# Attention outputs turned in 32x32 blocks on VectorE instead of by TensorE transposes

### What does this kernel compute?

```python
# x, ctx: (4, 512, 256) f32; 16 heads of 16; scale = 16 ** -0.5
def _L0_xattn_ref(x, mem, W_kv, W_q, W_proj, b_proj):
    kv = (mem @ W_kv).reshape(B, Nkv, 2, HEADS, HEAD_DIM)
    k = kv[:, :, 0].transpose(0, 2, 1, 3)
    v = kv[:, :, 1].transpose(0, 2, 1, 3)
    q = (x @ W_q).reshape(B, Nq, HEADS, HEAD_DIM).transpose(0, 2, 1, 3)
    attn = jax.nn.softmax(jnp.einsum('bhqd,bhkd->bhqk', q, k) * SCALE, axis=-1)
    out = jnp.einsum('bhqk,bhkd->bhqd', attn, v)
    out = out.transpose(0, 2, 1, 3).reshape(B, Nq, C)
    return out @ W_proj + b_proj

x = x + tanh(g_xattn[0]) * _L0_xattn_ref(_layernorm(x), ctx_1024, ...)
x = x + tanh(g_ffn[0]) * _L0_ffn_ref(_layernorm(x), ...)   # 8 experts, top 2, and a shared one
```

### Which lines change?

- `take_out`: VectorE transposes the bank of a unit's output (128x512) into SBUF in 32x32 blocks. In place of ScalarE's copy and four TensorE transposes. In each block of 32 columns, queries are then on the partitions, and 16 values, then the sums, lie along the free axis.
- `invert_sums`, `put_beside`: reciprocal of 128x16 sums, and the product of 128x256 values, written into one half of every 32-wide group of `beside`; two units share it.
- `turn_back`: after each second unit VectorE transposes `beside` (128x512) in 32x32 blocks into `attnT`, which is W_proj's operand as it stands; the rows of W_proj are put in the matching order on the host. The two transposes and the copy of each tile ahead of its projection are gone.
- These four stand at the beginning of VectorE's slot, between the maxima; VectorE's loop over the slots is written out. The projections of the last slot stand at other places, and VectorE's order after the last slot is another.

```diff
...
 
 K_RUNS = ((0, 1, 2), (0,), (0, 1))
 Q_RUNS = ((0, 1), (0, 1, 2), (0,))
-PROJECT_AT = ((3, 4, 6, 8, 12, 14), (0, 2, 4, 6, 12, 14))
+PROJECT_AT = ((3, 4, 6, 8, 12, 14), (0, 2, 4, 6, 8, 10))
 assert sum(map(len, PROJECT_AT)) == NT - TB
 
 QK_ORDER = [(a, b) for b in range(B) for a in (1, 0)]
...
             "p (s h n) -> p s h n", s=4, h=HG)
         v_unit = unit_region[:, 4 * HG * T:unit_words].rearrange("p (s k c) -> p s k c", s=4, k=TB)
 
-        attnT = xnT[:, :, N - T:N].rearrange("p c (s n) -> p s c n", s=TB)
+        attnT = rows[:, :, :].rearrange("p (b c r) n -> p b c (r n)", b=B, c=DC)
         used = [0]
 
         def work(words, pattern, **sizes):
...
         nm_res = sb("nm_res", [HG * TB, P])
         nm_parts = sb("nm_parts", [HG * TB, 3, P], BF16)
         o_sb = sb("o_sb", [P, 2, T])
-        logitsT = o_sb[:, UNITS % 2, :]
-        rinv = sb("rinv", [P, TB, HG])
+        turned_o, beside = o_sb[:, 0, :], o_sb[:, 1, :]
+        logitsT = turned_o
+        rinv = sb("rinv", [P, T // VW])
         empty = sb("empty", [P, 2, D])
         ones_bf = sb("ones_bf", [P, P], BF16)
         before = sb("before", [P, P], BF16)
...
                 act.wait_ge(nmT_ps, u + 1)
                 nc.scalar.copy(nmT[:, :], bank(7)[0:HG * TB, 0:P]).then_inc(nmT_sb, 1)
 
-            def copy_out(u, s):
-                act.wait_ge(pv_done, u * TB + TB)
-                nc.scalar.copy(o_sb[:, s, :], bank(6)).then_inc(o_done, 1)
-
             def exp_slot(u, g, first=False, more_max=True):
                 for k in range(TB * HG):
                     kt = k // HG
...
                         act.wait_ge(pv_done, u * TB + kt - 1)
                     act.wait_ge(score_ps, u * TB * HG + k + 1)
                     nc.scalar.activation(probs[:, k % 8, :], bank(4 + k % 2), ACT.Exp).then_inc(exp_done, 1)
-                    if k == 3 and not first:
-                        copy_out(u - 1, (g + 1) % 2)
                     if k == 5 and more_max:
                         copy_max(u + 1)
 
...
                     last = nc.scalar.copy(xnT[:, c, b * T:(b + 1) * T], rowsT_bank(b, c))
                 last.then_inc(rowsT_sb, 1)
 
-            for q in range(2):
-                act.wait_ge(atT_ps, NT - TB + 2 * q + 2)
-                nc.scalar.copy(attnT[:, 2 * q:2 * q + 2, :, :], bank(6 + q).rearrange("p (t c n) -> p t c n", t=2, c=DC)
-                               ).then_inc(atT_sb, 2)
             copy_rowsT(0)
-            std_of(2, B + 3)
             copy_rowsT(1)
             std_of(3, B + 4)
             copy_rowsT(2)
...
             nc.vector.tensor_scalar(bias_sb[:, :], bias_sb[:, :], tanh_g[:, 0:1], None, ALU.mult
                                     ).then_inc(bias_done, 1)
 
-            def normalise(u, b, g):
-                dve.wait_ge(oT_ps, u + 1)
-                o4 = bank(7).rearrange("p (t h w) -> p t h w", t=TB, h=HG)
-                nc.vector.reciprocal(rinv[:, :, :], o4[:, :, :, HD]).then_inc(rinv_done, 1)
+            def take_out(u):
+                dve.wait_ge(pv_done, u * TB + TB)
+                nc.vector.transpose(turned_o, bank(6)).then_inc(o_done, 1)
+
+            def invert_sums(u):
+                dve.wait_ge(o_done, u + 1)
+                nc.vector.reciprocal(rinv[:, :], turned_o.rearrange("p (k w) -> p k w", w=VW)[:, :, HD]).then_inc(rinv_done, 1)
+
+            def put_beside(u):
                 dve.wait_ge(rinv_done, u + 1)
-                dst = rows[:, bass.ds(b * TB, TB), g * HG * HD:(g + 1) * HG * HD].rearrange(
-                    "p t (h w) -> p t h w", h=HG)
-                nc.vector.tensor_tensor(dst, o4[:, :, :, 0:HD],
-                                        rinv[:, :, :].unsqueeze(3).to_broadcast([P, TB, HG, HD]), ALU.mult
-                                        ).then_inc(attn_rows, 1)
+                at = u % 2 * HD
+                nc.vector.tensor_tensor(beside.rearrange("p (k w) -> p k w", w=VW)[:, :, at:at + HD],
+                                        turned_o.rearrange("p (k w) -> p k w", w=VW)[:, :, 0:HD],
+                                        rinv[:, :].unsqueeze(2).to_broadcast([P, T // VW, HD]), ALU.mult
+                                        ).then_inc(beside_done, 1)
+
+            def turn_back(u):
+                dve.wait_ge(beside_done, u + 1)
+                nc.vector.transpose(attnT[:, u // NG, u % NG // 2, :], beside
+                                    ).then_inc(attn_done, 1)
 
             for p in range(8):
                 max_pair(2, p, 0)
 
-            def dve_slot(u, bu, gu, s, more_max):
-                for p in range(8):
-                    if more_max:
-                        max_pair(u + 2, p, s)
-                    if p == 5:
-                        normalise(u - 1, bu, gu)
-
-            with dve.Fori(0, B - 1) as b:
-                for r in range(1, NG + 1):
-                    dve_slot(b * NG + r, b, r - 1, r % 2, True)
-            dve_slot(UNITS - 3, B - 1, NG - 4, (UNITS - 3) % 2, True)
-
+            def dve_slot(u):
+                take_out(u - 1)
+                max_pair(u + 2, 0, u % 2)
+                invert_sums(u - 1)
+                max_pair(u + 2, 1, u % 2)
+                put_beside(u - 1)
+                for p in range(2, 8):
+                    max_pair(u + 2, p, u % 2)
+                    if p == 2 and u % 2 == 0:
+                        turn_back(u - 1)
+
+            for u in range(1, UNITS - 2):
+                dve_slot(u)
 
             def residual(t):
-
-                if t == 1:
+                if t == 0:
                     dve.wait_ge(resid_base, NT)
-                if t >= 1:
-                    dve.wait_ge(proj_ps, t)
-                    nc.vector.scalar_tensor_tensor(x_sb[:, t - 1, :], projected(t - 1), tanh_g[:, 0:1],
-                                                   x_sb[:, t - 1, :], ALU.mult, ALU.add).then_inc(x1_done, 1)
-                if t < NT - TB:
-                    dve.wait_ge(atT_ps, t + 1)
-                    if t >= TB:
-                        dve.wait_ge(proj_ps, t - TB + 1)
-                    nc.vector.tensor_copy(attnT[:, t % TB, :, :], turned(t).rearrange("p (c n) -> p c n", c=DC)
-                                          ).then_inc(atT_sb, 1)
+                dve.wait_ge(proj_ps, t + 1)
+                nc.vector.scalar_tensor_tensor(x_sb[:, t, :], projected(t), tanh_g[:, 0:1],
+                                               x_sb[:, t, :], ALU.mult, ALU.add).then_inc(x1_done, 1)
 
             def stats2(b):
                 dve.wait_ge(x1_done, (b + 1) * TB)
                 ln_stats(b, B + b + 1)
 
             for i, u in enumerate((UNITS - 2, UNITS - 1)):
-                for n, k in enumerate(PROJECT_AT[i]):
-                    if k > 11 and PROJECT_AT[i][n - 1] <= 11:
-                        normalise(u - 1, (u - 1) // NG, (u - 1) % NG)
+                take_out(u - 1)
+                invert_sums(u - 1)
+                put_beside(u - 1)
+                if u % 2 == 0:
+                    turn_back(u - 1)
+                for n in range(len(PROJECT_AT[i])):
                     t = i * len(PROJECT_AT[0]) + n
                     residual(t)
-                    if t > TB and t % TB == 1:
-                        stats2(t // TB - 1)
-            dve.wait_ge(pv_done, UNITS * TB)
-            nc.vector.tensor_copy(o_sb[:, (UNITS - 1) % 2, :], bank(6)).then_inc(o_done, 1)
-            ln_rstd(0, B + 1)
-            ln_rows(range(0, 2))
-            normalise(UNITS - 1, B - 1, NG - 1)
-            ln_rows(range(2, TB)).then_inc(rows_done, 1)
-            residual(NT - TB)
-            stats2(2)
-            ln_apply(1, B + 2)
-            for t in range(NT - TB, NT, 2):
+                    if t % TB == TB - 1:
+                        stats2(t // TB)
+            take_out(UNITS - 1)
+            invert_sums(UNITS - 1)
+            put_beside(UNITS - 1)
+            turn_back(UNITS - 1)
+            ln_apply(0, B + 1)
+
+            def last_residual(t):
                 dve.wait_ge(proj_ps, t + 2)
                 nc.vector.scalar_tensor_tensor(x_sb[:, t:t + 2, :], bank((5, 2)[t % TB // 2]).rearrange(
                     "p (t d) -> p t d", t=2), tanh_g[:, 0:1], x_sb[:, t:t + 2, :], ALU.mult, ALU.add).then_inc(x1_done, 2)
+
+            last_residual(NT - TB)
+            ln_apply(1, B + 2)
+            last_residual(NT - TB + 2)
             stats2(3)
             ln_apply(2, B + 3)
             ln_apply(3, B + 4)
...
                                             skip_group_check=True)
                 last.then_inc(pv_done, 1)
 
-            def turn_out(u, s, qt):
-                if qt == 0:
-                    pe.wait_ge(o_done, u + 1)
-                last = nc.tensor.transpose(bank(7)[:, qt * P:(qt + 1) * P], o_sb[:, s, qt * P:(qt + 1) * P], ident[:, :])
-                if qt == TB - 1:
-                    last.then_inc(oT_ps, 1)
-
```

(77 more changed lines are left out.)

### What did one profiled run look like?

One profiled execution on the slowest core, in us unless ns is written; L12 is line 12 of the kernel. 1 busy time (PEld: TensorE's weight loads), 2 busy tenths in 40 slices (PEclk: granted clock), 3 DMA queues, 4 the chain that ended last, 5 costly groups with the idle time before them and its releaser, 6 DMA issues.

```text
span 524.0 us, 8546 instructions
## 1 busy us (share of the span) xinstructions
PE 500.8 (96%) x2972; PEld 315.1 (60%) x2972; DVE 296.0 (56%) x538; ACT 271.5 (52%) x435; POOL 172.0 (33%) x193
## 2 busy tenths in 40 slices
PE   8989899999999999999989999999999999999992
PEld 6645433333333333334456466599999999999991
DVE  3765778877887788884565697133333333333321
ACT  1656277777777777775554303105444444444430
POOL 4400176772211111111000002104566666655642
PEclk9999999999999999999999999999999999999997
DMA  7999419977773666300003001222433334444432
GB/s 252 307 289 282 166 65 243 255 181 213 201 182 95 171 172 171 82 1 23 0 27 136 1 0 54 68 80 44 69 60 63 62 61 64 66 65 69 61 43 30
DMA packets 44882, 58.60 MB, mean 112 GB/s; under 512 B 6352, under 2 KB 36688, under 8 KB 44336
## 3 DMA queue, kind: packets, MB, share of 16 engines
q1 hardware_dynamic: 29536, 36.12, 25.2%
q0 software_dynamic: 7488, 10.23, 12.7%
q10 hardware_dynamic: 7824, 11.81, 7.0%
HBM read 37.89 MB, written 20.05 MB: 111 GB/s over the span
## 4 chain that ended last, share of the span: by engine, by line
PE 78%; DMA 9%; DVE 5%; issue 2%; ACT 2%; SPq 2%; POOLq 1%; POOL 0%; DVEq 0%
PE ps L1105 62%; PE ps L1191 11%; DMA out<-unit_region 5%; DMA x_sb<-in_x 2%; PE ps L1199 2%; PE ps L1477 1%; DVE neg_max L824 1%; ACT ctx_region L675 1%; DMA unit_region<-nm_parts 1%; DMA unit_region<-qk_parts 1%; SPq L344 1%; PE ps L1308 1%; DVE stats L775 1%; DVE rows L789 1%; SPq L363 0%
## 5 line engine op out<-in xcount | busy, mean ns | idle before, releaser
L824 DVE TENSOR_REDUCE neg_max<-ps 128x2 f32<-128x1024 f32 x128 | 151.2, 1219 | 42.2 <-PE ps L1105 41.8
L675 ACT ACTIVATE ctx_region<-ps 128x512 f32<-128x512 f32 x256 | 139.9, 595 | 57.9 <-PE ps L1105 57.7
L1105 PE MATMUL ps<-unit_region 96*128 96x512 bf16 (+1 forms) x512 | 133.2, 381 | 4.9 <-DMA unit_region<-qk_parts 1.8
L1105 PE MATMUL ps<-unit_region,ctx_region 128*128 128x128 f32 (+1 forms) x968 | 113.8, 274 | 0.0
L1105 PEld LDWEIGHTS ps<-unit_region,ctx_region 128*128 128x128 f32 (+1 forms) x968 | 110.5, 189 | 0.6 <-issue 0.3
L1105 PEld LDWEIGHTS ps<-unit_region 96*128 96x128 bf16 (+1 forms) x512 | 48.2, 98 | 97.7 <-ACT ctx_region L675 59.1
L562 POOL DMA_INDIRECT out<-unit_region x39 | 61.9, 1586 | 55.5 <-DMA out<-unit_region 52.4
L1105 PE MATMUL ps<-dn_region,unit_region 128*128 (+1 forms) x330 | 78.2, 379 | 0.0
L535 POOL DMA_INDIRECT unit_region<-x_rows,unit_region x39 | 38.7, 991 | 118.7 <-DVE unit_region L1059 81.6
L740 ACT COPY ctx_region<-up_region 128x1536 f32 x39 | 57.3, 1472 | 34.7 <-PE ps L1105 31.8
L1191 PE MATMUL ps<-ctx_region,unit_region 128*32 128x512 f32 x512 | 68.2, 604 | 2.2 <-ACT ctx_region L675 0.7
(11 more groups left out here) (152 smaller groups left out, 408.5 us busy)
## 6 DMA issues: line engine op xcount, KB each, us to landing
up_region<-in_w_upT ACTq DMA_DIRECT2D x9, 768.0 KB, 4.5
qk_parts<-up_region SPq DMA_DIRECT2D x32, 192.0 KB, 3.2
unit_region<-qk_parts SPq DMA_DIRECT2D x32, 192.0 KB, 4.5
v_rows<-dn_region SPq DMA_DIRECT2D x4, 1024.0 KB, 5.8
unit_region<-qk_parts SPq DMA_DIRECT2D x32, 128.0 KB, 4.5
unit_region<-v_rows SPq DMA_DIRECT2D x16, 256.0 KB, 5.4
dn_region<-in_w_downT ACTq DMA_DIRECT2D x9, 384.0 KB, 5.6
ctx_region<-in_ctxT SPq DMA_DIRECT2D x4, 512.0 KB, 11.2
```

The costliest lines, as they stand in the source:

```text
L675: nc.scalar.activation(probs[:, k % 8, :], bank(4 + k % 2), ACT.Exp).then_inc(exp_done, 1)
L824: nc.vector.tensor_reduce(neg_max[:, s, 2 * p:2 * p + 2], bank(2 * (p % 2), 2), AX.X, ALU.max, negate=True).then_inc(max_done, 1)
L1105: return nc.tensor.matmul(o_, w, m, start=start, stop=stop)
```

### How long did it take before?

| what | value |
|---|---|
| time, median of 3 runs | 526.12 us (525.05 to 528.61) |
| the profiled execution, its own time | 525.73 us |
| its span in the trace | 524.0 us |
| TensorE, matmuls | 500.8 us busy, 96% |
| VectorE | 296.0 us, 56% |
| ScalarE | 271.5 us, 52% |
| GpSimd | 172.0 us, 33% |
| chain that ended last | TensorE 78%, DMA 9%, VectorE 5%, ScalarE 2% |

### Did it help?

Change in run time: -1.5%.

The changed kernel takes 518.4 us (median of 4 runs, 517.45 to 519.33) against 525.72 us for the kernel before in the same comparison (4 runs, 525.05 to 528.61): a ratio of 0.985, 95% interval 0.981 to 0.989. It is 7.3 us faster; 12 us were forecast (514 us, range 508 to 521). The span of the profiled execution went from 524.0 to 515.9 us, by 8.1 us.

The account below looks back on a forecast made before the run. TensorE was taken to bound the attention. Gains of 6.5 us in full slots, 2.6 + 1 + 1 in the last two and 1 behind them sum to 12 us, giving 514 us, range 508 to 521.

Parts of the forecast that it names:

- The transposes of the outputs bounded the slots: Full attention slots: four transposes fewer take 0.59 us off TensorE's chain per slot, up to 7.7 us over 13 slots.
- VectorE keeps up: Attention slots: VectorE needs 10.8 us, or 11.5 us where a unit is turned back, just under TensorE's 11.6 us.
- maxima that come late: Full slots: some maxima come late for their banks, so 6.5 us is counted instead of up to 7.7 us.
- The way to a slower kernel: VectorE's slots: a 128x512 float32 transpose takes about 2 us, giving about 533 us; slower by over 1% had chance 0.06.
- The gain of the full slots: The 13 full attention slots: 6.5 us gained in all.
- The last two slots: Last two slots: 2.6 us from 24 row transposes, 1 us from output transposes, about 1 us from waits for copied attnT.
- Behind the last slot: After the last slot: four VectorE instructions of about 2.2 us replace copies, transposes and division; about 1 us gained.
- the same projection: After the last slot: the projection following the four VectorE instructions stays as it was before the change.

### Why was the prediction right in direction and too large?

The kernel became faster by 1.5%, from 525.7 to 518.4 us, because TensorE, which bounds the attention, lost work and waits in every slot: in the traces the full slots gained 5.6 us and the last two 4.2 us. It did not become faster by the forecast 12 us, mainly because the stretch behind the last slot, which was forecast to gain 1 us, lost 2.2 us.

**The transposes of the outputs bounded the slots: right, a little smaller.** The prediction took all four from TensorE's chain, 0.59 us a slot. With four transposes of the identity put back into each slot, and nothing else, the kernel took 522.4 us, against 518.7 us for the changed kernel beside it, and slots of 11.60 us became 12.04. So they are worth 0.44 us of a plain slot. The other 0.15 us of the rows that were added up stay: the chain shows them again in the score matmuls that now follow the product with V directly (1.89 us in place of 1.74). The 0.62 us that a plain slot really gained has a second part that the prediction did not have: TensorE's first product with V in a slot had to wait for ScalarE's copy of the output. With a ScalarE copy put back and TensorE waiting for it, slots became 0.21 us longer; with the copy put back and no wait, they stayed at 11.60 us and the kernel took 517.3 us. That 0.62 lies near the forecast 0.59 is luck: two errors of a few tenths cancelled. The two were not put back together in one run.

**VectorE keeps up: right on average.** The prediction priced a 32x32-block transpose of 128x512 float32 like a copy, at 0.69 us; it measured 0.71 and 0.70 us. It put VectorE's slot at 10.8 us, or 11.5 with the turning back, just under TensorE's 11.6, and took 1.2 us off the gain of the full slots for maxima that come late. In two slots read from the trace VectorE was busy for 10.4 us, and for 10.9 us with the turning back. The slots with turning back still took 11.88 us in place of 11.60, since TensorE waited for a pair of maxima that came late behind it: the program lets TensorE run two pairs of banks ahead, and an extra 0.7 us between two maxima is more than that levels out. Over the six full slots with turning back that is 1.7 us. The Trainium skill, "Vector Engine (DVE) Microarchitecture Reference", section 3.8, states that the transpose is pipelined to sustain one element per cycle per lane; that the transpose takes as long here as a copy (0.71 against 0.69 us) agrees with it. The way to a slower kernel, a transpose of 2 us, did not occur.

**The gain of the full slots: 5.6 us in place of 6.5.** By the lengths of the regular slots it would have been 6.4 us. The rest went to a wait that the prediction did not have: in a few slots TensorE waits for the row maxima of the unit, which GpSimd prepares and a DMA brings. Slots longer than the regular ones took 1.8 us in all after the change and 1.0 us before it, and 1.4 and 0.6 us of that are these waits. The last section shows them.

**The last two slots: right.** 2.6 us for 24 transposes of rows, 1 us for output transposes and 1 us for waits were forecast, 4.6 together; the two slots took 27.5 us in place of 31.7, 4.2 us less. Of the parts only one was measured: with the output transposes put back, the two slots took 28.2 us, 0.75 us more.

**Behind the last slot: wrong, and the step that failed.** The prediction said that the chain of four VectorE instructions would lead to "the same projection", and that 1 us would be gained. The four instructions were as forecast, 2.2 us. Two things were not.

First, the projection was not the same. Before, TensorE was itself part of this chain, with transposes of the output and of the rows; its longest idle time ahead of the last projections was 0.91 us. After, it has nothing to do for 2.42 us while VectorE works alone. In the profiles of four of the five kernels with this gap, the granted clock then fell to 0.50 (1.2 GHz), and the last projections took 5.3 to 6.7 us in place of 3.6. With 20 transposes of the identity in the gap the clock stayed at 1.00, the projections took 3.7 us, and the kernel took 515.6 us against 518.7. That 3.0 us by the medians holds the low clock of 1.7 to 3 us that the traces show. All executions, with and without a profile, agree: the mean granted clock of the whole execution was at most 0.992 in 25 of 26 with the gap, and 0.993 to 0.995 in all eight with the gap filled. In the changed kernel's own trace the low clock is 1.8 us of the 3.2 us by which this stretch missed its forecast. The Trainium skill, "TensorE: Matmul & The Clock Gate", section on the PE-mode transpose, says that transposes do not count as work for the clock as other matmuls do. Here the clock was 1.00 ahead of the gap and stayed there through 2.4 us of nothing but transposes, so for keeping the clock the measurement goes against it; whether they would raise a low clock no run here shows.

Second, the change moved the turning of the normalised rows behind the projections and made even the first two batches wait for all residuals. With the gap filled and this wait taken away, the router began 14.7 us behind the last product with V, against 16.3 us with the wait and 15.6 us before the change. That is about the gain of 1 us that was forecast, and the two losses together are the 3.1 us that hid it (17.8 us in the changed kernel against 14.7). In the kernel's time this part shows less clearly, 0.6 us with overlapping runs.

### What carries over to other kernels?

Taking work off the bounding engine pays what lies on its chain, and each wait of that engine for the data of the removed step counts beside its instructions; read when the instruction behind it begins in both traces. The rows of the removed instructions in the chain can overstate what they are worth: here 0.59 us of rows were worth 0.44 us, since a part passed to the next instruction. When a serial chain moves wholly to another engine, look at what TensorE does meanwhile: an idle stretch like the 2.42 us here can cost as much in the clock of the matmuls behind it (1.7 to 3.0 us) as the moved work takes (2.2 us), and cheap matmuls into a free bank can prevent it. An engine whose average load fits a slot can still be late in the slot where an extra instruction stands between two buffers that the other engine needs next.

### What did the runs show of the hardware that was not expected?

- The granted clock fell to 0.50 behind 2.42 us without matmuls, in a program that had kept TensorE nearly full for 200 us, and in one trace with the same gap it stayed at 1.00. The gap follows two waits of 0.47 and 0.96 us for ScalarE in all of these traces. What decides between the two was not found.
- The kernel before shows no low clock in its trace before the end of the span, yet 9 of its 20 executions beside the experiments had a mean granted clock of 0.992 or less too, and they were the slower ones (524.98 to 528.67 us, against 524.26 to 524.92 us for the other eleven). Where the clock falls in them, no trace shows. So a lower mean clock is not new with the change; what is new is a place where the clock nearly always falls.
- In a few full slots TensorE stood still for 0.3 to 1.0 us ahead of the first two score matmuls of a slot, for example in these lines of the changed kernel's chain:

```profile
132.76 1.50 PE ps L1097 x6
134.27 0.96 issue
135.23 0.60 PE ps L1097 x2
```

The profile names no releaser there, but the transfers do. In the program the first score matmul of a slot waits for the row maxima of its unit (`nm_parts`). The last of their three DMAs was issued at 130.2 us and took 4.8 us to land, so it landed at 135.0, 0.2 us before TensorE went on. In the kernel before, one slot was longer in the same manner (115.12 - 102.14 = 12.98 us), and there the chain shows the transfer itself:

```profile
107.34 5.15 DMA unit_region<-nm_parts
112.49 0.22 issue
```

For the next unit, from 141 us on, the same three DMAs took 1.7 to 1.8 us to land. In every trace in which TensorE waited over 0.2 us at this place, it went on 0.2 us after such a landing. So the path of the maxima over ScalarE, GpSimd and a DMA is a second limit of the slots, close behind TensorE, when transfers are slow. That a shorter slot runs into it sooner is likely, but no run varied it alone. The trace with the ScalarE copy and its wait, with its longer slots, had no such wait. These waits move a comparison of two traces by about a microsecond; the length of single slots is the steadier measure.
